# Splitting all seven message chunks of the first message-passing layer

### Which function is being tuned?

```python
for i in range(3):
    msg = jax.nn.relu(x[src] + edge_attr)
    aggr = jax.ops.segment_sum(msg, dst, num_segments=6250)
    h = x + aggr
    h = h @ W1[i] + b1[i]
    h = jax.nn.relu(_bn(h, g_mlp[i], be_mlp[i]))
    h = h @ W2[i] + b2[i]
    h = _bn(h, g_out[i], be_out[i])
    if i != 2:
        h = jax.nn.relu(h)
    x = h
```

### Which lines change?

In layer 1 the chunks 1, 3 and 5 are split too. All layers now share one set of three message places, each with a rounded part and a rest, in place of the two split and two whole places that layer 1 had. The order of the work and everything else is as before.

```diff
-SPLITS = ((0, 2, 4, 6), (0, 1, 2, 3, 4, 5, 6), (0, 1, 2, 3, 4, 5, 6))
-SPLIT_PLACES = ({0: 0, 2: 1, 4: 0, 6: 1},) + 2 * ({0: 0, 1: 1, 2: 2, 3: 0, 4: 1, 5: 2, 6: 1},)
-WHOLE_PLACES = ({1: 0, 3: 1, 5: 0}, {}, {})
+SPLITS = 3 * ((0, 1, 2, 3, 4, 5, 6),)
+SPLIT_PLACES = 3 * ({0: 0, 1: 1, 2: 2, 3: 0, 4: 1, 5: 2, 6: 1},)
...
-    of = SPLIT_PLACES[n] if c in SPLITS[n] else WHOLE_PLACES[n]
+    of = SPLIT_PLACES[n]
...
-        all_split_msg, _ = placed("all_split_msg", [P, 3, 2, G_TILES, D], F32R, NODES_AT)
-        two_split_msg, at = placed("two_split_msg", [P, 2, 2, G_TILES, D], F32R, NODES_AT)
-        whole_msg, at = placed("whole_msg", [P, 2, G_TILES, D], F32, at)
+        split_msg, at = placed("split_msg", [P, 3, 2, G_TILES, D], F32R, NODES_AT)
...
-        split_msgs = (two_split_msg, all_split_msg, all_split_msg)
+        split_msgs = LAYERS * (split_msg,)
...
-                    to = split_msgs[n][:, SPLIT_PLACES[n][c], 0, inner, :] if c in SPLITS[n] else whole_msg[:, WHOLE_PLACES[n][c], inner, :]
+                    to = split_msgs[n][:, SPLIT_PLACES[n][c], 0, inner, :]
...
-                        if c in SPLITS[n]:
-                            ins = pe.matmul(ps[:, 7, 0:2 * D].rearrange("p (k d) -> p k d", d=D), dst_hot[:, HOT[c], b % G_TILES, :],
-                                            split_msgs[n][:, SPLIT_PLACES[n][c], :, b % G_TILES, :], start=(b == 0), stop=(b == BLOCKS - 1))
-                        else:
-                            ins = pe.matmul(ps[:, 7, 0:D], dst_hot[:, HOT[c], b % G_TILES, :].bitcast(F32),
-                                            whole_msg[:, WHOLE_PLACES[n][c], b % G_TILES, :], start=False, stop=False)
+                        ins = pe.matmul(ps[:, 7, 0:2 * D].rearrange("p (k d) -> p k d", d=D), dst_hot[:, HOT[c], b % G_TILES, :],
+                                        split_msgs[n][:, SPLIT_PLACES[n][c], :, b % G_TILES, :], start=(b == 0), stop=(b == BLOCKS - 1))
```

### What does the profiler show before the change?

One profiled execution on the slowest core, in us unless ns is written; L12 is line 12 of the kernel. 1 busy time (PEld: TensorE's weight loads), 2 busy tenths in 40 slices (PEclk: granted clock), 3 DMA queues, 4 the chain that ended last, 5 costly groups with the idle time before them and its releaser, 6 DMA issues.

```text
span 4076.0 us, 151539 instructions
## 1 busy us (share of the span) xinstructions
PE 3848.4 (94%) x50509; PEld 3719.3 (91%) x50510; DVE 3562.3 (87%) x6832; ACT 3071.4 (75%) x7847; POOL 2832.3 (69%) x2594
## 2 busy tenths in 40 slices
PE   3899997999999999989999999899999989999998
PEld 3899987999999999979999999699999969999996
DVE  7799985777777777778998999799999989999997
ACT  4799994677777777767777777678888867888886
POOL 0188885777777777757777777277777736777773
PEclk7899998999999999999999999899999999999999
DMA  9999999898889888869999999599999958999995
GB/s 140 199 306 313 320 307 270 242 246 252 243 251 249 250 248 251 253 201 312 338 331 321 331 333 333 164 306 318 314 318 312 320 173 280 318 317 315 313 319 187
DMA packets 710002, 1132.45 MB, mean 278 GB/s; under 512 B 157402, under 2 KB 535084, under 8 KB 709564
## 3 DMA queue, kind: packets, MB, share of 16 engines
q1 hardware_dynamic: 493068, 787.26, 57.7%
q10 hardware_dynamic: 133200, 176.14, 17.8%
q0 software_dynamic: 83552, 166.66, 12.8%
HBM read 883.83 MB, written 246.33 MB: 277 GB/s over the span
## 4 chain that ended last, share of the span: by engine, by line
PE 78%; DVE 9%; DMA 3%; ACT 3%; issue 3%; SPq 2%; POOL 1%; ACTq 0%; DVEq 0%; PEld 0%
PE ps L2056 20%; PE ps L1962 15%; PE ps L2080 13%; PE ps L1949 12%; PE ps L2104 7%; PE ps L2083 4%; DMA unit_x<-gin_rows,unit_src 2%; PE ps L2151 2%; DVE field L1378 1%; DVE sums L1378 1%; DVE pos_hot L1389 1%; PE ps L2094 1%; ACT pos_hot L995 1%; POOL unit_x L942 1%; DMA h_rows<-att 1%
## 5 line engine op out<-in xcount | busy, mean ns | idle before, releaser
L942 POOL DMA_INDIRECT unit_x<-gin_rows,unit_src x1449 | 1446.2, 998 | 490.1 <-issue 329.5
L879 POOL DMA_INDIRECT attr_by_slot<-abuf,ridx x1020 | 1260.1, 1235 | 461.3 <-issue 309.3
L2056 PE MATMUL ps<-x_parts,src_turned 128*128 128x128 bf16 x15876 | 1136.4, 221 | 22.5 <-ACT ps L1159 19.5
L2056 PEld LDWEIGHTS ps<-x_parts,src_turned 128*128 128x128 fp8e4 x15876 | 948.8, 99 | 69.4 <-issue 26.3
L1159 ACT ACTIVATE ps<-sums 128x512 f32<-128x512 f32 x1512 | 825.5, 546 | 126.9 <-DVE all_split_msg L1694 71.8
L1067 ACT ACTIVATE val<-ps,val 128x128 f32<-128x128 f32 x2597 | 720.0, 376 | 182.7 <-DVE val L1521 182.7
L1687 DVE TENSOR_TENSOR dst_hot<-ps,dl_slot 128x896 fp32r<-128x896 f32 x756 | 814.4, 1077 | 3.6 <-issue 0.4
L1962 PE MATMUL ps<-val,src_hot 128*128 128x129 f32 x5194 | 692.2, 282 | 2.0 <-ACT val L1067 1.5
L2080 PE MATMUL ps<-all_split_msg,dst_hot 128*128 128x256 f32 x3528 | 649.0, 304 | 13.7 <-DVE all_split_msg L1694 13.5
L1167 ACT ACTIVATE all_split_msg<-ps 128x512 fp32r<-128x512 f32 x1008 | 544.1, 540 | 146.0 <-PE ps L2056 120.4
L1962 PEld LDWEIGHTS ps<-val,src_hot 128*128 128x128 f32 x5194 | 617.9, 192 | 2.7 <-ACT val L1067 1.8
(11 more groups left out here) (268 smaller groups left out, 5691.1 us busy)
## 6 DMA issues: line engine op xcount, KB each, us to landing
sums<-attr_by_slot SPq DMA_DIRECT2D x756, 448.0 KB
turned_hot<-rows_by_block ACTq DMA_DIRECT2D x392, 384.0 KB
attr_by_slot<-zeros SPq DMA_DIRECT2D x36, 3136.0 KB
unit_attr<-in_edge_attr SPq DMA_DIRECT2D x204, 448.0 KB
abuf<-in_edge_attr SPq DMA_DIRECT2D x68, 960.0 KB
src_turned<-src_hots SPq DMA_DIRECT2D x504, 112.0 KB
src_row<-rows_by_group SPq DMA_DIRECT2D x252, 112.0 KB
src_hots<-src_turned SPq DMA_DIRECT2D x252, 112.0 KB
```

The lines of the kernel that those rows point to most:

```text
L879: pool.indirect_dma_start(out=attr_table, out_offset=bass.IndirectOffsetOnAxis(ap=ridx[:, g, t0 + t:t0 + t + 1], axis=0), in_=abuf[:, k % ...
L942: pool.indirect_dma_start(out=unit_x[:, half_place(k), t, :], out_offset=None, in_=gin_rows[n], in_offset=bass.IndirectOffsetOnAxis(ap=uni ...
L2056: ins = pe.matmul(ps[:, BANK[h], k * D:(k + 1) * D], src_turned[:, b * P:(b + 1) * P], x_parts[:, part, b, :], start=False, stop=(k == til ...
```

### What were the times without the change?

| | |
|---|---|
| median of 3 runs | 4075.69 us (4072.48 to 4076.11) |
| profiled execution | 4077.8 us, its span 4076.0 us |
| PE busy | 3848.4 us (94%) |
| PEld busy | 3719.3 us (91%) |
| DVE busy | 3562.3 us (87%) |
| ACT busy | 3071.4 us (75%) |
| POOL busy | 2832.3 us (69%) |
| granted TensorE clock, mean | 0.974 |

### What did the forecast say?

TensorE bounds layer 1 before, VectorE after: 22.44 us plus 0.3 idle, taken as 22.75 us a group, is 1.96 us longer; times 36 groups, 71 us. 4075.7 + 71 = 4146 us, between 4125 and 4172.

### What happened to the run time?

The edit cost 1.3% of the run time.

| | before | after |
|---|---|---|
| median, the two measured side by side | 4074.09 us | 4128.54 us |
| ratio, 95% interval | | 1.0133 (1.0117 to 1.0149) |
| span of the profiled execution | 4076.0 us | 4130.9 us |
| profiled execution | 4077.8 us | 4133.18 us |

The account below looks back on a forecast made before the run.

Parts of the forecast that it names:

- TensorE bounds layer 1 before, and what it saves is lost: Layer 1: TensorE, busy 595.85 of 600 us, falls to about 18.4 us a group; the 2.3 us saved are waited away.
- VectorE's need: Layer 1: six more subtractions add 3.18 us to VectorE's 19.26, making 22.44 us a group, above the present 20.79.
- Idle time of VectorE: Layer 1: VectorE's waits for gathers shrink from 1.53 us; 0.3 us a group is left idle.
- the forecast of 71 us more: Layer 1: 22.75 us a group, 1.96 us longer, times 36 groups, adds 71 us.
- The attention stage and layers 2 and 3 stay as they are: Outside layer 1: the attention stage and layers 2 and 3 do not change.
- The way to the other side: Layer 1: subtractions fall into VectorE's waits, its operations run shorter, 2.3 us come back; about 4065 us; faster had chance 0.03.
- GpSimd's pace as the next bound: Layer 1, in the faster case: GpSimd's pace of about 20.5 us a group sets the end, about 4065 us.

### Why was the prediction right?

The main cause: in layer 1 VectorE was already busy 19.26 of the 20.8 us of each group, because there it also makes the seven source tables of each group (4.9 us). Splitting three more message chunks gives it six more subtractions a group; they raise its time to 22.1 us, past the old group time, and VectorE sets the pace without a gap (599.91 of 600 us busy). Layer 1 grew from 747.9 to 797.4 us, and the kernel took 4128.54 us against 4074.09. With the subtractions made on VectorE, but TensorE's float32 matmuls kept and not made to wait for those rests (which are then left out of the sum), the kernel was slower by the same ratio, 1.0132, and layer 1 took 797.2 us. With all chunks split and VectorE's source tables cut to a seventh of their width (so the gathered rows are not the right ones), it was level with the kernel before, ratio 0.9996. With the message places of the change and the old four split chunks it was level too, 0.9996.

Point by point:

- TensorE bounds layer 1 before, and what it saves is lost. Right: its chain of waits was TensorE's by some 90%, and of 600 us of layer 1 TensorE afterwards spent 519.45 working and 80.6 waiting for VectorE's subtractions. The size was a little off: 18.4 us a group was forecast, and the 519.45 us of 27.1 groups make 19.1. The forecast priced an added chunk as the average of the four split before, and one of those four was summed in a single row of seven matmuls, in 1.07 us. On the timeline the added ones are summed in two halves with other matmuls between them, in 0.72 to 0.74 and 0.60 us. Some four halves a group also start after a wait, where the records of neighbouring matmuls no longer overlap. The size of each part was not measured by a run. It made no difference to the time: with 49 us more of TensorE's work in the 600 us, layer 1 took as long.
- VectorE's need, forecast as 19.26 + 3 x 1.06 = 22.44 us a group. The right mechanism, but the term was 0.3 us too large: the measured need is 22.1 us, an increase of 2.84 and not of 3.18. The mean lengths of all VectorE's operations add up to 21.4 us a group before and 24.8 after, which is 3.5 more and not the 3.66 of three pairs (678 + 543 ns each), mostly since a source table fell from 697 to 674 ns on average. And more of them overlap: 2.1 us a group before, 2.7 after, 0.14 more than the three pairs had been given. Before, some operations started after a wait and so overlapped nothing in front of them; after the change none waits, which would account for it. Why a table became shorter was not isolated.
- Idle time of VectorE, forecast as 0.3 us a group because its waits for gathers would shrink. They went altogether, from 25.0 us in the 600 to none, and the idle time was 0.09 us in the whole stretch of 27 groups. The two terms together, 0.34 and 0.3 us in each of 36 groups, are 23 us: they take the forecast of 71 us more down to 48, and layer 1 grew by 49.5. The 54 us of the whole kernel hold some 5 us that are not told from scatter, so that they come nearer to the forecast is luck.
- The attention stage and layers 2 and 3 stay as they are. Right, for the two layers as measured: 1458.7 and 1458.4 us. The attention stage ended 4.3 us later, within what it varies by.
- The way to the other side, in which the subtractions vanish in VectorE's present waits. There were 1.53 us a group of such waits, and they did take part of the work: with one chunk more split, 1 us of VectorE's time, the kernel became 13 us faster (ratio 0.9967, 0.9950 to 0.9984). With three chunks it was too much.
- GpSimd's pace as the next bound, at 20.5 us a group. That price was too high: it came from gathers of 1000 ns on average, and with five chunks split GpSimd kept up with 20.2 us a group, at 963. In all six kernels the median gather took 0.95 us, and only longer ones move the mean; without them GpSimd's 14 gathers and two scatters, each with 0.30 us behind it, make 20.1 us, so that with five chunks split GpSimd had hardly any room left either. With VectorE relieved the chain of waits was GpSimd's by 65%, not counting the pauses between its transfers, yet at 20.7 us a group, with 0.6 us of longer gathers whose cause stays open. TensorE was idle for 1.5 us a group there, and none of it showed in the time.

The Trainium skill says in "VectorE: DVE Perf Modes", section "The TRN2 errata — SBUF-src ops pay a fixed extra latency per instruction", that a float32 `tensor_tensor` add takes (N + 151) / 0.96 ns, measured at N = 512 and 2048; for 896 elements that makes an estimate of 1.09 us. The trace agrees within 1.5%: the addition of gathered rows to edge attributes is recorded with 1.077 us in the kernel after, and the target table, a `tensor_tensor` comparison of the same width, with 1.075. In a full queue the target table costs less than that: the next operation starts 1.00 us after its start. The same page says, in "The DRAIN you can't avoid", that a next operation that is not held starts earlier than the emptying of the pipeline. The 0.07 us between the two numbers fit that.

The Trainium skill advises in "Perfetto Trace Analysis", section "Identifying Performance Opportunities", to improve the most-contended engine, and notes that which one it is can change over time. Before the change it did not: TensorE led in the whole span with 94%, and in the stretches of layer 1 and of layer 2 with 595.85 and 595.08 of 600 us. Taking work from it in layer 1 made VectorE the busiest there, with 599.91 us, while in layer 2 TensorE kept the lead, with 592.98.

### What carries over to other kernels?

Before work is moved from the bounding engine to another, add up the receiver's time per turn of the loop in that very stage: what counts is its free time there (here 1.5 us a group, against 3 us of new work), not its share of the whole span (87%). Move in steps, until both are full: one chunk moved of three made this kernel 0.3% faster and left TensorE busy for 20.0 and VectorE for 20.2 of the 20.2 us of a group; all three made it 1.3% slower. Two of three were not run. And price an operation on a full in-order engine by the distance from its start to the next start, not by its recorded length.

### What did the runs show of the hardware?

- On a full VectorE the recorded operations overlap by 0.07 to 0.08 us: subtractions of 512 and 384 columns are recorded as 0.68 and 0.54 us and take 0.60 and 0.46 from start to start, a target table of 896 columns 1.07 and 1.00. VectorE reached 599.91 of 600 us, with the semaphore instructions of its loop between the operations.
- The median indirect gather of GpSimd took 0.95 us in every kernel here, and the next began 0.30 us behind its end; the idle time is put down to "issue" or to whatever semaphore came last, in stages where GpSimd sets the pace and where it does not. Busy plus this idle time filled the 600 us in every kernel, within 0.2% (466.18 + 134.2 us in the kernel after, where VectorE was the bound), so it is the chain of waits, and not that sum, that tells whether GpSimd is the bound. What varies is the share of longer gathers: 8% took over 1.0 us with five chunks split and 36% in the kernel after, where one of 2.23 us reads

```profile
2204.71 2.23 POOL L939 DMA_INDIRECT unit_x<-gin_rows,unit_src  x1 [0.30 <-issue]
```

  The mean there is 1089 ns; 14 x 0.14 = 1.9 us a group over the median is close to the 2.0 us that lie between 20.1 and the 22.1 us of VectorE's pace. So a gather's recorded time seems to hold its waiting; that is inferred from these numbers, and no run isolated it.
- A tile's float32 matmul of 128 columns costs TensorE more than the float32r matmul of 256 columns: 174.7 us for 607 tiles (two instructions each) against 145.1 us for 805, that is 0.29 and 0.18 us.
